# Rows of h transposed by DMA during attention, last block's row tiles in another order, routed weights converted first

## The diff under test

The high and low rows of h are written to a row buffer in SBUF (hrow_hi, hrow_lo, the second half of xn_f), and SyncE transposes them from there by DMA into xtTh and xtTl, 8 transposes a block, during attention for the first seven blocks and behind the loads of the weights for the last. The 8 blocks' transposes on TensorE and their copies on ScalarE are gone, and the up products read xtTh and xtTl. The last block's tiles are worked on in another order on VectorE, with the order of GpSimd's powers to match; the denominator's square is worked out in another way; the rows of h of the first three tiles are made on ScalarE with a bias, that of the fourth on VectorE; the four factors mk become one operation behind them. The router's b1 selection moves ahead of the last block's low split, the first two w1 splits follow that, and the combine weights come behind them. On ScalarE the high parts of the first two w1 pieces come first and the w2 pieces later. TensorE's first up product waits for the high part of w1 alone, the low part being used in the third term, and its warm-up transposes are 48 in one place. Declarations of tiles and semaphores are left out.

```diff
@@ -136,6 +137,9 @@
         Wf = zbuf[:, 0, 0:KD * D].rearrange("p (k n) -> p k n", k=KD)
         xtf = accs[:, :, :].rearrange("p t w -> p (t w)")[:, 0:BLK]
         xdiag = xn_f[:, 0]
+        hrow = xn_f[:, 1].rearrange("p t d -> p (t d)").bitcast(F16)
+        hrow_hi = hrow[:, 0:TB * D]
+        hrow_lo = hrow[:, TB * D:2 * TB * D]
         b2all = xn_f[:, :, :, :].rearrange("p u t d -> p (u t) d")
         w1f = lw[:, 0:NQ * KD * FC].rearrange("p (q k f) -> p q k f", q=NQ, k=KD)
         w2f = lw[:, NQ * KD * FC:NQ * KD * FC + NQ * 2 * D].rearrange("p (q s d) -> p q s d", q=NQ, s=2)
...
@@ -284,13 +287,9 @@
             at = 4 * IB * (jp - LATE) + 18 * IB if jp < NP - 1 else 0
             return lw16[:, at:at + 2 * IB], lw16[:, at + 2 * IB:at + 4 * IB]
 
-        def htdst(b, part):
-
-            if b < NB - 3:
-                return sc16[:, b % 2, part, :]
-            if b == NB - 1:
-                return sc16[:, 1, part, :]
-            return acc16[:, (2, 0)[b - (NB - 3)] + part, :]
+        HT = 16 * 2 * TB
+        AT_RAW = (0, 2, 3, 6)
+        AT_X1 = (1, 4, 5, 7)
         halves = (slice(0, TB // 2), slice(TB // 2, TB))
 
         lflat = nc.dram_tensor("lflat", [1, 2 * S], F32, kind="Internal").ap()
...
@@ -320,6 +319,15 @@
             load_lw(1, LWCUT[1], LWCUT[2])
             load_lw(2, 0, LWCUT[0])
 
+            def h_transposes(b, landed):
+
+                for buf, rows in ((xtTh, hrow_hi), (xtTl, hrow_lo)):
+                    for t in range(TB):
+                        sp.dma_start_transpose(bass.AP(buf, b * BLK + t * P, [[NB * BLK, P], [IB, KD], [1, P]]),
+                                               rows[:, t * D:(t + 1) * D]).then_inc(landed, 16)
+            for b in range(NB - 1):
+                sp.wait_ge(epi_ok, b + 1)
+                h_transposes(b, ht_in)
 
             for e in range(TOP):
                 sp.wait_ge(route_ok, e + 1)
...
@@ -331,6 +339,10 @@
                     sp.dma_start(w2f[:, q], w2_d[bass.ds(ex, 1), f * FC:(f + 1) * FC, :]
                                  .rearrange("a (s p) d -> p (a s) d", p=P)).then_inc(w2_in[q], 16)
 
+            sp.wait_ge(h_high, 1)
+            sp.wait_ge(h_low, 1)
+            h_transposes(NB - 1, ht_last_in)
+            sp.wait_ge(ht_last_in, HT)
             sp.dma_start(b2all, bass.AP(b2_d.tensor, 0, [[0, P], [D, E], [1, D]])).then_inc(b2_in, 16)
             ov = out_d[0].rearrange("(g t p) d -> g p t d", t=TB, p=P)
             for g in range(NB - 1):
...
@@ -357,6 +369,7 @@
             pool.memset(tcol[:, :], 1.0 / S).then_inc(consts, 1)
             pool.memset(hsum[:, :], 0.0).then_inc(consts, 1)
             pool.memset(mk[:, :], 0.0).then_inc(x1_kept, 1)
+            pool.memset(nbias[:, :], 0.0).then_inc(ht_in, 1)
             pool.iota(rev[:, :], [[-1, E]], base=E, channel_multiplier=0,
                       allow_small_or_imprecise_dtypes=True).then_inc(consts, 1)
 
...
@@ -407,11 +420,20 @@
                     power(NB + 2 * b + u, u)
                 pool.wait_ge(ec, EC * b + 7 + 2 * TB)
                 finish_x1(b)
-            for t in range(TB):
-                for u in range(2):
-                    part_power(3 * NB - 2 + 2 * t + u, u, slice(t, t + 1))
-            pool.wait_ge(mk_ok, TB)
-            pool.wait_ge(h_tile, TB)
+            def tile_power(at, u, t):
+
+                part_power(3 * NB - 2 + at, u, slice(t, t + 1))
+            tile_power(AT_RAW[0], 0, 0)
+            tile_power(AT_X1[0], 1, 0)
+            tile_power(AT_RAW[1], 0, 1)
+            tile_power(AT_RAW[2], 0, 2)
+            tile_power(AT_X1[1], 1, 1)
+            tile_power(AT_X1[2], 1, 2)
+            tile_power(AT_RAW[3], 0, 3)
+            tile_power(AT_X1[3], 1, 3)
+            pool.wait_ge(mk_ok, 1)
+            pool.wait_ge(h_tile, TB - 1)
+            pool.wait_ge(h_last, 1)
             finish_x1(NB - 1)
 
             with pool.Fori(0, NB - 1) as b:
...
@@ -547,20 +569,6 @@
             with pe.Fori(1, NB - 1) as b:
                 attention(b)
 
-            def h_transposes(b):
-
-                pe.wait_ge(epi_ok, b + 1)
-                for part, src in enumerate((xtTh, xtTl)):
-
-                    dst = htdst(b, part)
-                    for k in range(KD):
-                        for t in range(TB):
-                            at = b * BLK + t * D + k * P
-                            mm = pe.transpose(dst[:, k * IB + t * P:k * IB + t * P + P],
-                                              src[:, at:at + P], ident[:, :])
-                mm.then_inc(ht_last if b == NB - 1 else ht_ok, 1)
-
-
             lb = NB - 1
 
             def pv_tile(jp, t, stop=False):
...
@@ -600,17 +608,9 @@
             for jp in range(LATE - 2, LATE + 1):
                 for t in range(2, TB):
                     pv_tile(jp, t)
-            for t in range(TB - 1):
+            for t in range(TB):
                 for jp in range(LATE + 1, NP):
                     pv_tile(jp, t, stop=(jp == NP - 1))
-            pe.wait_ge(z_ok, NB * NP)
-            h_transposes(0)
-            h_transposes(1)
-            for jp in range(LATE + 1, NP):
-                pv_tile(jp, TB - 1, stop=(jp == NP - 1))
-            pe.wait_ge(ht_hi, 1)
-            pe.wait_ge(ht_lo, 1)
-            h_transposes(2)
 
             def mean_part(rows, first=False, last=False):
 
...
@@ -627,32 +627,17 @@
                 if t == 0:
                     mean_part(hsum, first=True)
                 mean_part(accs[:, t, 0:D])
-            pe.wait_ge(ht_hi, 2)
-            pe.wait_ge(ht_lo, 2)
-            h_transposes(3)
-            pe.wait_ge(h_tile, TB)
+            pe.transpose(acc[:, 2, 0:E * FT], b1rows[:, :], identf[0:E * FT, 0:E * FT]).then_inc(b1t_ok, 1)
+            pe.wait_ge(h_last, 1)
             mean_part(accs[:, TB - 1, 0:D], last=True).then_inc(hmean_ok, 1)
             pe.wait_ge(meanT_ok, 1)
             for k in range(KD):
                 mm = pe.matmul(acc[:, 1, 0:E], meanT[:, k:k + 1].broadcast_to([P, P]), gate[:, k, :],
                                start=(k == 0), stop=(k == KD - 1))
             mm.then_inc(logit_ok, 1)
-            pe.transpose(acc[:, 2, 0:E * FT], b1rows[:, :], identf[0:E * FT, 0:E * FT]).then_inc(b1t_ok, 1)
-            pe.wait_ge(ht_hi, 3)
-            pe.wait_ge(ht_lo, 3)
-            h_transposes(4)
-            pe.wait_ge(b1c_ok, 1)
-            h_transposes(5)
-            pe.wait_ge(lexp_ok, 1)
-            pe.wait_ge(route_ok, TOP)
-            h_transposes(6)
-            pe.wait_ge(ht_hi, 4)
-            pe.wait_ge(ht_lo, 4)
-            warm_up(WARM // 8 * 2, 1)
-            h_transposes(NB - 1)
-            pe.wait_ge(ht_hi, 5)
-            pe.wait_ge(ht_lo, 5)
-            warm_up(WARM // 8 * 2, 0)
+            pe.wait_ge(z_ok, NB * NP)
+            warm_up(WARM // 8 * 6, 1)
+            pe.wait_ge(ht_in, HT * (NB - 1) + 1)
 
 
             def up(b, q, u, n, loaded=False, first=False):
...
@@ -660,9 +645,10 @@
                     pe.wait_ge(gelu_ok, 2 * n - 2)
                 if not loaded:
                     pe.wait_ge(w1_hi, q + 1)
-                    pe.wait_ge(w1_lo, q + 1)
                 for s in range(2):
-                    for i, (wm, hm) in enumerate(((w1h, xnTh), (w1l, xnTh), (w1h, xnTl))):
+                    for i, (wm, hm) in enumerate(((w1h, xtTh), (w1h, xtTl), (w1l, xtTh))):
+                        if not loaded and s == 0 and i == 2:
+                            pe.wait_ge(w1_lo, q + 1)
                         for k in range(KD):
                             mm = pe.matmul(sc[:, u, s, :], wm[:, q, k, s * P:(s + 1) * P], tr(hm, b, k, 0, IB),
                                            start=(i == 0 and k == 0), stop=(i == 2 and k == KD - 1))
...
@@ -671,8 +657,9 @@
             def down(b, q, u, n, loaded=False, fresh=False):
                 pe.wait_ge(g_ok, n + 1)
                 if fresh and q == 0:
-                    pe.wait_ge(ht_hi, NB - 1)
-                    pe.wait_ge(ht_lo, NB - 1)
+                    pe.wait_ge(b1c_ok, 1)
+                    pe.wait_ge(lexp_ok, 1)
+                    pe.wait_ge(route_ok, TOP)
                 if not loaded:
                     pe.wait_ge(w2_hi, q + 1)
                     pe.wait_ge(w2_lo, q + 1)
...
@@ -725,10 +712,9 @@
                     down(b, q, q % 2, n, loaded=not first, fresh=first)
 
             up(0, 0, 0, 0, first=True)
-            pe.wait_ge(ht_last_hi, 1)
-            pe.wait_ge(ht_last_lo, 1)
             up(0, 1, 1, 1, first=True)
             ffn(0, first=True)
+            pe.wait_ge(ht_last_in, HT)
             with pe.Fori(1, NB - 1) as b:
                 ffn(b)
             last_ffn(NB - 1)
...
@@ -839,19 +825,18 @@
                 attention(b)
             attention(NB - 1, last=True)
 
-            def copy_hT(b):
-                act.wait_ge(ht_ok, b + 1)
-                act.activation(xnTh[:, b * BLK:(b + 1) * BLK], htdst(b, 0), ACT.Copy).then_inc(ht_hi, 1)
```

(139 more changed lines are left out.)

## The computation

```python
def layernorm(x, eps=1e-05):
    m = jnp.mean(x, axis=-1, keepdims=True)
    v = jnp.var(x, axis=-1, keepdims=True)
    return (x - m) / jnp.sqrt(v + eps)

def attn(x, W, b):                       # x [1, 4096, 256]
    x_tran = jnp.matmul(x, W) + b
    weights = jnp.einsum('bsd,btd->bst', x_tran, x)
    lw = 1.0 / (abs(s - t) + 1e-7) * (s != t)
    weights = jnp.exp(jnp.tanh(weights * lw)) * (1.0 - jnp.eye(steps))
    weights = weights / (jnp.sum(weights, axis=-1, keepdims=True) + 1e-7)
    return jnp.matmul(weights, x)

def ffn(h, gate_w, w1, b1, w2, b2):      # h [1, 4096, 256]
    probs = jax.nn.softmax(h.mean(axis=1) @ gate_w)
    top_w, top_i = jax.lax.top_k(probs, 2)
    top_w = top_w / top_w.sum(axis=-1, keepdims=True)
    combine = zeros((1, 8)) with top_w at top_i
    for e in range(8):
        hmid = gelu(jnp.einsum('bth,hf->btf', h, w1[e]) + b1[e])   # exact gelu
        out = out + combine[:, e] * (jnp.einsum('btf,fh->bth', hmid, w2[e]) + b2[e])
    return out

x = x + layernorm(attn(layernorm(x), W, b))
x = x + layernorm(ffn(layernorm(x), ...))
```

## Baseline

| | |
|---|---|
| time, median of 3 runs | 1077.79 us (1076.16 to 1077.87) |
| profiled execution, own time | 1076.02 us |
| profiled execution, span | 1074.2 us |
| mean granted clock of TensorE | 0.996 |
| TensorE matmuls busy | 1056.6 us (98%) |
| VectorE busy | 745.5 us (69%) |
| ScalarE busy | 429.0 us (40%) |
| GpSimd busy | 86.6 us (8%) |
| chain that ended last | TensorE 89%, VectorE 6%, issue 3%, ScalarE 1% |

### One profiled run, no edit

How to read it: one execution, slowest core, us unless ns; L and a number is a source line. 1 busy time by engine, 2 the same in 40 slices (tenths; PEclk the granted TensorE clock), 3 DMA queues, 4 the chain that set the end, 5 groups by cost and what they waited for, 6 DMA issues and landing times.

```text
span 1074.2 us, 19991 instructions
## 1 busy us (share of the span) xinstructions
PE 1056.6 (98%) x7393; PEld 710.9 (66%) x7393; DVE 745.5 (69%) x1150; ACT 429.0 (40%) x522; POOL 86.6 (8%) x81
## 2 busy tenths in 40 slices
PE   7999999999999999999999999999999999999998
PEld 4666666666666666666666666676666666666665
DVE  6999588578579579669668768777754554544546
ACT  5665433443443343343443343447323222222221
POOL 2223001001001002002002001020000000000001
PEclk9999999999999999999999999998999999999999
DMA  9000000000000000000000000005000000000001
GB/s 318 6 0 0 1 1 0 0 0 0 0 0 0 0 0 0 0 0 0 0 0 0 0 1 1 0 1 197 1 1 20 20 0 20 20 0 20 20 0 41
DMA packets 14506, 18.44 MB, mean 17 GB/s; under 512 B 1360, under 2 KB 13968, under 8 KB 14096
## 3 DMA queue, kind: packets, MB, share of 16 engines
q1 hardware_dynamic: 13584, 17.80, 4.8%
q10 hardware_dynamic: 896, 0.30, 0.1%
HBM read 13.87 MB, written 4.23 MB: 17 GB/s over the span
## 4 chain that ended last, share of the span: by engine, by line
PE 89%; DVE 6%; issue 3%; ACT 1%; POOL 0%; DMA 0%; DVEq 0%; ACTq 0%; POOLq 0%
PE sc L462 28%; PE sc L667 15%; PE acc L474 9%; PE acc L476 9%; PE acc L478 9%; PE acc L686 5%; PE acc L687 5%; PE acc L684 5%; PE sc L449 2%; DVE htot L1052 1%; DVE zbuf L980 1%; DVE ph L997 1%; DVE pl L999 1%; PE sc L435 0%; DMA xres<-in_L_attn_x_dram 0%
## 5 line engine op out<-in xcount | busy, mean ns | idle before, releaser
L768 ACT ACTIVATE zbuf<-zbuf 128x1024 f32<-128x1024 f32 x128 | 135.3, 1057 | 337.5 <-DVE zbuf L980 337.5
L474 PE MATMUL acc<-vmat,ph 128*128 (+1 forms) x976 | 265.9, 272 | 2.3 <-DVE pl L999 2.3
L476 PE MATMUL acc<-vmat,ph 128*128 (+1 forms) x976 | 266.9, 273 | 0.0
L478 PE MATMUL acc<-vmat,pl 128*128 (+1 forms) x976 | 265.2, 272 | 0.0
L980 DVE TENSOR_TENSOR zbuf<-sc,lw 128x1024 f32<-128x1024 f32 x128 | 156.6, 1224 | 148.1 <-PE sc L462 147.4
L999 DVE TENSOR_TENSOR pl<-ebuf,ph 128x1024 f16<-128x1024 f32 x124 | 170.1, 1372 | 4.3
L870 ACT ACTIVATE ebuf<-sc,b1sel 128x512 f32<-128x512 f32 x128 | 80.9, 684 | 210.0 <-PE sc L667 210.0
L462 PE MATMUL sc<-xtTh,xnTh 128*128 (+1 forms) x512 | 152.2, 379 | 3.9 <-DVE xtTh L972 2.3
L462 PE MATMUL sc<-xtTl,xnTh 128*128 (+1 forms) x512 | 152.3, 379 | 0.0
L462 PE MATMUL sc<-xtTh,xnTl 128*128 (+1 forms) x512 | 152.2, 379 | 0.0
L1315 DVE CAST ph<-ebuf 128x1024 f16<-128x1024 f32 x62 | 43.0, 694 | 142.4 <-PE acc L687 142.3
(11 more groups left out here) (209 smaller groups left out, 1079.9 us busy)
## 6 DMA issues: line engine op xcount, KB each, us to landing
lw<-in_L_ffn_w_dram SPq DMA_DIRECT2D x16, 256.0 KB, 5.4
xres<-in_L_attn_x_dram SPq DMA_DIRECT2D x7, 512.0 KB, 7.1
out_dram<-xres SPq DMA_DIRECT2D x7, 512.0 KB, 2.9
lw<-lflat SPq DMA_DIRECT2D x1, 1792.0 KB, 14.8
lw<-lflat SPq DMA_DIRECT2D x1, 1232.0 KB, 10.1
xn_f<-in_L_ffn_b_dram SPq DMA_DIRECT2D x1, 1024.0 KB, 9.6
lw<-lflat SPq DMA_DIRECT2D x1, 1008.0 KB, 4.8
out_dram<-xres SPq DMA_DIRECT2D x4, 128.0 KB, 1.7
```

The costliest lines, as they stand in the source:

```text
L474: pe.matmul(acc[:, t, 0:D + 1], ph[:, u, s * IB + t * P:s * IB + (t + 1) * P], vtile(jt, 0, D + 1), start=(start and s == 0), stop=False)
L476: pe.matmul(acc[:, t, 0:D], ph[:, u, s * IB + t * P:s * IB + (t + 1) * P], vtile(jt, VLO, D), start=False, stop=False)
L478: mm = pe.matmul(acc[:, t, 0:D + 1], pl[:, u, s * IB + t * P:s * IB + (t + 1) * P], vtile(jt, 0, D + 1), start=False, stop=(stop and s == 1))
L768: act.activation(zbuf[:, u], zbuf[:, u], ACT.Tanh).then_inc(tanh_ok, 1)
```

## Timing with the edit

The kernel needs nearly the same time, 0.14% less.

The changed kernel takes 1074.97 us, the median of 20 runs (1073.42 to 1077.81), against 1076.22 us for the kernel before in 20 runs (1076.07 to 1077.87). The ratio is 0.9986, with a 95% interval of 0.9979 to 0.9992: a small gain, outside its uncertainty. The gap between the medians is 1.25 us, between the means 1.6 us, since the times of the kernel before lie in two groups, 12 runs near 1076.2 us and 8 near 1077.8. The profiled execution of the changed kernel took 1075.61 us. The head of its page shows what went away: 185 instructions, 112 of them matmuls, and 11.5 us of ScalarE, while the span is only 0.5 us shorter.

What follows compares the result with a forecast made beforehand. The prediction took TensorE to bound attention and the expert layer, with the change acting on the seam between. An earlier start of 2.5 us, less 0.8, less 0.3, about 1.5 us net, gave 1076.2 us, range 1074.0 to 1078.8.

Steps and rivals of the forecast that it cites:

- the 0.2% that the prediction held likeliest: Whole kernel: time within 0.2% of the kernel before, chance 0.47, against 0.40 for faster and 0.13 for slower.
- step 3: Given back before the first down product: combine weights behind two weight splits delay the first gelu split, 0.8 us.
- Step 1: Last block's row tiles: fewer GpSimd waits and row operations moved to ScalarE make the last row of h 1.8 us sooner.
- Step 2: Index to expert layer: only the start of index-to-conversion shifts; TensorE waits for conversion alone; start about 2.5 us sooner.
- Its other two terms: Expert layer's start: last row of h 1.8 us sooner, and about 0.7 us from TensorE waiting for conversion alone.
- the forecast's path: VectorE before the first down product: combine weights make the first gelu split late, 0.8 us given back.
- Step 4: Seam: TensorE idles without its transposes, so mean and logit matmuls may run slower, about 0.3 us.
- Step 5: DMA transposes: earlier blocks' have some 80 us each and cost nothing; the last block's could delay b2.
- the danger named: Last block: eight DMA transposes of 3 us or more ahead of b2's load stall VectorE, then TensorE; about 1082 us.

## Looking back

### Why the time was right and two of its terms were not

The prediction was 1076.2 us, 1.5 us below the kernel before in the runs shown then; measured were 1074.97 against 1076.22 us, a gain of 1.25 us, and 0.9986 as a ratio lies within the 0.2% that the prediction held likeliest. The net came out, but out of other terms than those forecast: the start of the expert layer moved twice as far as forecast, and over five times as much was given back behind it. That the two errors cancelled is luck. The forecast also started from 1077.79 us, which lies in the upper of the two groups of times of the kernel before, and that alone puts it 1.6 us high.

Moments below are in us after VectorE's first operation on the last block's first tile (its denominator), in the kernel before and in the changed one.

**What the gain is.** The last row of h is ready 1.9 us sooner (11.26 instead of 13.12 us), and this reaches the router's index as 1.7 us, because no transpose or copy stands between the rows and the mean product any more. This is the main cause of the measured gain, and it takes both halves of it. With the tiles of before put back in the changed kernel the time was 1076.66 us, 1.7 us above the changed kernel's and level with the kernel before (ratio 0.9999, 0.9990 to 1.0008, which just overlaps the changed kernel's 0.9979 to 0.9992). With the new tiles alone in the kernel before the ratio was 1.0000 (0.9990 to 1.0009), since TensorE's transposes of block 3 at half clock, and ScalarE's copies, then stood ahead of the last mean product and the index came 1.0 us later instead of sooner. With those moved out of the way, and TensorE's transposes otherwise kept, the kernel took 1074.51 us (ratio 0.9977, 0.9968 to 0.9986), and index, first up product and first down product came 1.5 us sooner. DMA transposes are one way to clear that path, not the source of the gain.

The pair of profiled executions, before and changed, shows less than the times do: the first down product came 0.7 us sooner and the span was 0.5 us shorter, since the changed kernel gave much back there (step 3).

**Step 1, the tile chain: right in size, its working not.** The prediction took 1.8 us off the last row of h, and it measured 1.86 us. It had each tile wait for GpSimd twice, 0.43 and 0.66 us, so that the two middle tiles would save 2.2 us, and row operations that go to ScalarE would save some 0.7 us more; that sum is 2.9 us and not 1.8. In the kernel before VectorE waited 0.66, 0.43, 0.43 and 0.43 us before the four residuals, and 0.66 us before the last row of h alone; the first three rows had no wait.

```profile
712.29 0.48 DVE L1221 SCALAR_TENSOR_TENSOR xres<-acc,rstd,xres 128x256 f32<-128x256 f32 x1 [0.66 <-POOL rstd L402]
...
714.57 0.41 DVE L1233 TENSOR_SCALAR accs<-xres,mv,rstd 128x256 f32<-128x256 f32 x1
```

The waits fell from 2.61 to 1.90 us, by 0.7 us. The other 1.15 us is VectorE's own work, for most part the three rows of h: the next operation starts 0.07 us behind the one that replaces a row, where a row took 0.41 us.

**Step 2, the start of the expert layer: mis-sized, the step that failed.** The prediction had it that from the index to ScalarE's first conversion of weights nothing changes but the start, and put the first up product 2.5 us earlier. It came 5.3 us earlier (24.73 to 19.44 us). Its other two terms held: the last row of h, and 0.75 us between conversion and up product where 0.7 us was forecast. In the kernel before, the 6.79 us between index and conversion weren't the load's: behind its gelu table ScalarE had four copies of transposed rows to make, from 730.12 to 733.74 us, and the first piece had landed at 731.7 us.

```profile
730.12 1.00 ACT L844 ACTIVATE xnTh<-sc 128x1024 f16<-128x1024 f16 x1
731.03 1.01 ACT L845 ACTIVATE xnTl<-sc 128x1024 f16<-128x1024 f16 x1
731.93 1.02 ACT L844 ACTIVATE xnTh<-sc 128x1024 f16<-128x1024 f16 x1
732.83 1.03 ACT L845 ACTIVATE xnTl<-sc 128x1024 f16<-128x1024 f16 x1
```

The changed kernel shows the load by itself, 3.96 us from index to conversion. With four such copies put back it was 6.84 us, the first up product was 2.9 us later again, and the kernel took 1078.28 us. The deleted copies were in the diff and weren't priced.

**Step 3, what is given back: far too small, and in the profiled execution by another path.** The prediction charged 0.8 us for VectorE's late chain of combine weights, behind which the split of the first gelu would come late. From the first up product to the first down product it was 7.76 us and is 12.36 us, which is 4.6 us more. Three terms make it up. TensorE stands 1.94 us for the first gelu, which is behind the conversion of the third w1 piece in ScalarE's queue, and that piece lands 6.23 us after its issue, fifth in a stream of 256 KB loads. It stands 0.81 us for VectorE's low split of the same piece. And it then runs eight matmuls at half clock: from the first of them to the first down product it is 3.23 us, where eight take 1.72 us at the 215 ns each of the kernel before, that is 1.5 us lost. With each wait counted from where the next matmul was due (2.1 and 1.0 us) the sum is 4.6 us.

With this piece loaded third instead of fifth the clock stayed at full in the profiled execution, and the kernel took 1073.84 us, 1.1 us below the changed kernel. There the forecast's path did hold: the chain that ended last ran through the combine weights and the first gelu's split, and 1.8 us was given back, not 0.8. With the wait filled by 32 small transposes it took 1074.04 us, also at full clock, but the piece had landed sooner in that execution and the two intervals overlap, so that the price of the clock is not shown by it.

Removing the transposes and copies freed 3.6 us between index and first up product, and this is how most of it was spent again before the first down product. How much varies: in the profiled execution with the tiles of before the third piece landed in 4.98 us, 2.4 us was given back at full clock, and the first down product came 1.0 us sooner than in the kernel before; the median time still was no shorter.

The Trainium skill, in "TensorE: Matmul & The Clock Gate", section "Wait — 56ns, not 53.3ns?", gives 426.7 ns from start to start for a matmul of 512 columns at 1.2 GHz and 215.7 ns at 2.4 GHz. The trace agrees within about 1%: at half clock six matmuls take 2.53 us from start to start (739.24 to 741.77), 422 ns each, and in the kernel before twelve take 2.58 us (735.26 to 737.84), 215 ns each.

**Step 4, the clock in the seam: right, at half the size.** The prediction allowed 0.3 us for slower mean and logit products. The last mean product takes 1.01 us instead of 0.86, and row to index went from 3.30 to 3.45 us, that is 0.15 us. The fall of the clock that cost more was the one among the up products, which the prediction didn't have.

**Step 5, the DMA transposes: right as far as the traces show.** Those of earlier blocks cost nothing that shows in the span. For the last block the danger named was eight transposes of 3 us or more each ahead of the load of b2, for 1082 us. SyncE issues one every 1.3 us, b2 was asked for at 748.80 us, 11 us later than before, and VectorE waited for it once, for 0.6 us, without TensorE behind it. The first fence is SyncE's timeline, the second its place in the list of waits.

```profile
737.33 5.15 SPq L326 DMA_TRANSPOSE xtTh<-xn_f  x4
742.52 5.12 SPq L326 DMA_TRANSPOSE xtTl<-xn_f  x4
748.80 0.36 SPq L346 DMA_DIRECT2D xn_f<-in_L_ffn_b_dram  x1
```

```profile
DVE b2c L1344 <- DMA xn_f<-in_L_ffn_b_dram: 0.6, 1, 0.6
```

**What stays open.** The changed kernel scatters more than the kernel before (1073.42 to 1077.81 us). The second fall of the clock is in the changed kernel's profiled execution; in that of the changed kernel with the tiles of before TensorE waited 0.72 and 0.81 us at the same places and the clock stayed at full. How often it falls over the unprofiled executions wasn't seen. That the scatter comes from it, and from how the weight pieces land, is argued and not shown. Nor is it shown what lies between the end of the span and the time: this is 1.7 or 1.8 us in all runs of the three kernels that transpose on TensorE, but 2.0 to 3.2 us in 5 of 20 runs of the changed kernel and in 6 of 11 with the tiles of before, and a cost of the DMA transposes may stand there. The DMA transposes, the earlier conversion and the first up product's start on the high part weren't tried one by one, nor were the order of the tiles and their cheaper operations. Neither was it tried to load the third piece third and also move VectorE's low split ahead.

### What to carry to other kernels

Before taking a gap between an index and the first use of what it loads as the load's latency, look at what the converting engine did meanwhile: here copies filled it, and the first piece had landed 2 us before it was converted. An earlier start of a pipeline is worth only what its next inputs allow, so price the second and third step too: the issue order of the loads, and what stands behind them in an engine's own queue. When filler work such as transposes is taken off TensorE, count what its idle time does to the clock, and try the parts of a change both ways, since two halves can each be worth nothing alone. Two errors that cancel leave a forecast right by luck, so compare its terms and not only its sum.

### What the runs showed of the hardware

- A transpose by DMA of 128x256 float16 from SBUF to SBUF takes SyncE's queue 1.25 us to issue (32 of each part, 1.17 to 1.29 us), and lands a median 2.4 us after its issue. During attention it disturbed nothing that shows in TensorE's windows: 597.74 us busy from 100 to 700 us, 597.73 before.
- Loads of one queue don't land at the pace of their issue: in the changed kernel the first w1 piece of 256 KB landed in 2.8 us, the third, fifth in the queue and issued 2.67 us after the first, in 6.2 us. With the tiles of before the same piece, in the same place of the queue, landed in 5.0 us. The Trainium skill, in "DMA: Bandwidth & Descriptors", section "Queues, rings and completion order", says that a later write may finish before an earlier one; no run here shows which piece overtook which.
- The kernel's first 20 us run in one of two ways. In the window from 10 to 20 us the granted clock was 1.00 in five of the eight kernels' profiled executions and 0.83 in three, and in these three the first tile of the last block came at 712.0 to 712.1 us instead of 710.4 to 710.7. The times of the kernel before lie in two groups as far apart, 1076.07 to 1076.23 and 1077.70 to 1077.87 us in 20 runs. That the two go together is argued and not shown, as no execution of its upper group was profiled.

```profile
10.00:20.00 10.00, 7.26 (x35) 3.15 (x34) 7.28 (x18) 4.92 (x8) 1.01 (x1) 1.00 1.03 347
```

```profile
10.00:20.00 10.00, 7.45 (x26) 2.92 (x27) 5.99 (x17) 4.65 (x8) 1.01 (x1) 0.83 1.07 363
```

The first of these rows is the changed kernel's, the second that of the changed kernel with the third w1 piece loaded third.

- The time counts something behind the last instruction of the span: 1.7 or 1.8 us in 57 runs of the kernel before and in 22 of the two kernels that have its transposes on TensorE and the new tiles. Of 51 runs of four kernels with DMA transposes 23 show 2.0 to 3.2 us; the one with the filler shows 1.7 or 1.8 us in all 8. The runs don't tell what it is.
